# Row minima moved between stages, plain fp32 products in four groups, and half of the last chunk's masks added by VectorE

## The diff under test

More minima are taken in stage two: 40 of the 64 pairs there instead of 29. Of the third chunk (c = 2), 12 pairs are taken in stage two instead of 5; of the fourth, 6 pairs in the loop of chunk 1 instead of 1, and 10 in that of chunk 2 instead of 15. Plain fp32 products are used in all of group 6, on every second step of group 4, and on 22 steps of group 5. Loads of pens are issued by a rule (`pens_wanted`) in place of a table. The first least values are spread one tile earlier in chunk 0 (tile 12), and some small steps move. In the last chunk, the masks of 8 of 16 pairs are loaded as pens and added by VectorE; the accumulating DMA adds the other 8. GpSimd lifts 12 tiles of that chunk, on other places.

```diff
@@ POOL_TILES
-        3: tuple(t for t in range(TILES) if t % 5 in (2, 4)),
+        3: tuple(t for t in range(TILES) if t % 4 == 3 or t % 8 == 2),
@@ tasks
     BACK_TASKS = {
-        2: chunk_tasks(0, (0, 1)),
-        3: chunk_tasks(0, (2, 3)),
-        4: chunk_tasks(0, (4, 5)) + chunk_tasks(1, range(5)),
-        5: chunk_tasks(1, (5,)) + chunk_tasks(0, (6, 7)) + chunk_tasks(1, (6, 7)),
-        6: chunk_tasks(0, (8, 9)) + chunk_tasks(1, (8, 9)) + chunk_tasks(2, (0, 1)) + chunk_tasks(0, (10, 11)),
-        7: chunk_tasks(1, (10, 11)) + chunk_tasks(2, (2, 3, 4)),
+        2: chunk_tasks(0, range(4)),
+        3: chunk_tasks(0, (4, 5)),
+        4: chunk_tasks(1, range(6)) + chunk_tasks(0, (6,)),
+        5: chunk_tasks(0, (7,)) + chunk_tasks(1, (6, 7)) + chunk_tasks(0, (8, 9)) + chunk_tasks(1, (8, 9)),
+        6: chunk_tasks(2, range(10)) + chunk_tasks(0, (10, 11)) + chunk_tasks(1, (10, 11)),
+        7: chunk_tasks(2, (10, 11)) + chunk_tasks(0, (12, 13)) + chunk_tasks(1, (12, 13)),
     }
-    FIRST_TASKS = chunk_tasks(0, range(12, 16))
-    NEXT_TASKS = chunk_tasks(1, range(12, 16))
-    LATE_TASKS = {1: chunk_tasks(2, range(5, 16)) + chunk_tasks(3, (0,)), 2: chunk_tasks(3, range(1, 16))}
+    FIRST_TASKS = chunk_tasks(0, (14, 15))
+    NEXT_TASKS = chunk_tasks(1, (14, 15))
+    THIRD = 12
+    LATE_TASKS = {1: chunk_tasks(2, range(THIRD, 16)) + chunk_tasks(3, range(6)), 2: chunk_tasks(3, range(6, 16))}
     FOLD_STEPS = {
...
-        6: tuple(range(0, 24, 2)) + (27, 28, 29, 30),
-        7: (6, 7, 8, 11, 14, 15, 16, 19, 22, 23),
+        6: tuple(range(20)) + tuple(range(21, 29)),
+        7: (6, 7, 8, 11, 21, 22, 23, 24, 26, 27, 30, 31),
     }
+    HAND_PAIRS = tuple(range(0, PAIRS, 2))
+    USES = TASKS + chunk_tasks(CHUNKS - 1, HAND_PAIRS)
+    def pens_wanted(n, g, s):
+        while n < IN_FIRST - 1:
+            c, j = TASKS[n]
+            free = user_before(n) is None or folded_at(user_before(n)) <= (g, KP * (s + 1) - 2)
+            if not free or (2 * c + 1) * SLOTS + j // (KP // 2) >= g * SLOTS + s or folded_at(n)[0] > g + 1:
+                break
+            n += 1
+        return n
     def whole(g, k):
-        return g == GROUPS - 1
+        return g >= 6 or (4 <= g and k % 2 == 0) or (g == 5 and k >= 20)
@@ block.sync
-                    for _ in range(PENS_LOADED.get(g, (0,) * SLOTS)[s]):
+                    while n < pens_wanted(n, g, s):
                         load_pens(n)
                         n += 1
...
+            n = load_many_pens(IN_NEXT - n)
             sp.wait_ge(x1_ready, GROUPS)
...
             load_x1(0)
-            n = load_many_pens(IN_NEXT - n)
             n = load_many_pens(6)
             load_x1(1)
-            n = load_many_pens(6)
+            n = load_many_pens(len(LATE_TASKS[1]) - 6)
             write_rows(0)
             load_x1(2)
-            n = load_many_pens(3)
+            n = load_many_pens(4)
             write_rows(1)
...
@@ block.gpsimd
-                    add_mask(c, j)
+                    if c < JOINED or j not in HAND_PAIRS:
+                        add_mask(c, j)
@@ block.tensor
-                        if t == 12:
+                        if t == 11:
                             pe.wait_ge(values_ready, GROUPS)
                             pe.wait_ge(dst_ready, GROUPS)
                             turn_nearest(0, 1)
-                        if t == 13:
+                        if t == 12:
                             spread_least(1)
-                        if t == 27:
+                        if t == 25:
                             pe.wait_ge(shift_made, 2)
                             turn_nearest(1, 2)
-                        if t == 28:
+                        if t == 27:
                             spread_least(2)
@@ block.scalar
-                act.wait_ge(mask_added[t // 2], 16 * (c + 1))
+                if c == JOINED and t // 2 in HAND_PAIRS:
+                    act.wait_ge(hand_masked, 2 * HAND_PAIRS.index(t // 2) + t % 2 + 1)
+                else:
+                    act.wait_ge(mask_added[t // 2], 16 * (c + 1))
@@ block.vector
-            for _ in range(2):
-                take_both(n)
-                n += 1
             for t in range(16, 20):
                 lift(0, t)
             keep_dst(GROUPS - 1)
-            for _ in range(2):
+            for _ in FIRST_TASKS:
                 take_both(n)
                 n += 1
...
-            LATE_STEPS = {1: (7, 8, 10, 11, 13, 14, 16, 17, 19, 21, 22, 24),
-                          2: (0, 1, 3, 4, 6, 7, 9, 10, 12, 13, 15, 16, 18, 19, 21)}
+            LATE_STEPS = {1: (7, 8, 10, 11, 15, 17, 19, 21, 23, 25), 2: tuple(range(0, 20, 2))}
+            def add_pen(t):
+                n = len(TASKS) + HAND_PAIRS.index(t // 2)
+                dve.wait_ge(pens_in[pen_place(n)], 16 * use_of_place(n))
+                dve.wait_ge(lifted_vector, lifts_by("vector", JOINED, t))
+                nc.vector.tensor_tensor(score_tile(t), score_tile(t), pen_places[pen_place(n)][:, t % 2, :], ALU.add)\
+                    .then_inc(hand_masked, 1)
...
                     if t not in POOL_TILES[c]:
                         lift(c, t)
+                    if c == JOINED and t // 2 in HAND_PAIRS:
+                        add_pen(t)
```

More of the change, by code:

```diff
@@ L89, in build @@
     BACK_TASKS = {
-        2: chunk_tasks(0, (0, 1)),
-        3: chunk_tasks(0, (2, 3)),
-        4: chunk_tasks(0, (4, 5)) + chunk_tasks(1, range(5)),
-        5: chunk_tasks(1, (5,)) + chunk_tasks(0, (6, 7)) + chunk_tasks(1, (6, 7)),
-        6: chunk_tasks(0, (8, 9)) + chunk_tasks(1, (8, 9)) + chunk_tasks(2, (0, 1)) + chunk_tasks(0, (10, 11)),
-        7: chunk_tasks(1, (10, 11)) + chunk_tasks(2, (2, 3, 4)),
-    }
-    FIRST_TASKS = chunk_tasks(0, range(12, 16))
-    NEXT_TASKS = chunk_tasks(1, range(12, 16))
-    LATE_TASKS = {1: chunk_tasks(2, range(5, 16)) + chunk_tasks(3, (0,)), 2: chunk_tasks(3, range(1, 16))}
+        2: chunk_tasks(0, range(4)),
[4 more added lines that the diff above has]
+        7: chunk_tasks(2, (10, 11)) + chunk_tasks(0, (12, 13)) + chunk_tasks(1, (12, 13)),
+    }
+    FIRST_TASKS = chunk_tasks(0, (14, 15))
+    NEXT_TASKS = chunk_tasks(1, (14, 15))
+    THIRD = 12
+    LATE_TASKS = {1: chunk_tasks(2, range(THIRD, 16)) + chunk_tasks(3, range(6)), 2: chunk_tasks(3, range(6, 16))}
     TASKS = [task for g in range(2, GROUPS) for task in BACK_TASKS[g]]         + FIRST_TASKS + NEXT_TASKS + LATE_TASKS[1] + LATE_TASKS[2]
     FOLD_STEPS = {
[L102 to L105, removed]
-        6: tuple(range(0, 24, 2)) + (27, 28, 29, 30),
-        7: (6, 7, 8, 11, 14, 15, 16, 19, 22, 23),
+        2: (8, 11, 14, 17, 21, 24, 27, 30),
+        3: (21, 24, 27, 30),
+        4: tuple(range(2, 30, 2)),
+        5: (2, 4, 6, 8, 10, 12, 21, 22, 24, 25, 27, 28, 30, 31),
+        6: tuple(range(20)) + tuple(range(21, 29)),
+        7: (6, 7, 8, 11, 21, 22, 23, 24, 26, 27, 30, 31),
     }
@@ L117, in pen_place @@
             return 7
-        if n < IN_FIRST:
+        if n < IN_NEXT:
             return (0, 1, 4)[n % 3]
-        if n < IN_NEXT:
-            return (0, 1, 5, 6)[n % 4]
         return (2, 3, 0, 1, 5, 6)[(n - IN_NEXT) % 6]
@@ L130, in user_before, with folded_at @@
         return max((e for e in range(n) if pen_place(e) == pen_place(n)), default=None)
+    def folded_at(n):
+        for g in range(2, GROUPS):
+            if n < len(BACK_TASKS[g]):
+                return g, FOLD_STEPS[g][2 * n + 1]
+            n -= len(BACK_TASKS[g])
+        return GROUPS, 0
+    def pens_wanted(n, g, s):
[6 more added lines that the diff above has]
+        return n
     def lifts_by(engine, c, t):
@@ L326, in build @@
         lifted_pool = sem("lifted_pool")
+        hand_masked = sem("hand_masked")
         mask_added = [sem(f"mask_added{j}") for j in range(PAIRS)]
@@ L369, in load_pens @@
             def load_pens(n):
-                c, j = TASKS[n]
+                c, j = USES[n]
                 batch = (2 * c + 1) * SLOTS + j // (KP // 2)
                 sp.wait_ge(mask_out[batch % MASKS], (batch // MASKS + 1) * 32)
-                if user_before(n) is not None:
-                    sp.wait_ge(nearest_taken, 2 * (user_before(n) + 1))
+                before = user_before(n)
+                if before is not None and before >= len(TASKS):
+                    sp.wait_ge(hand_masked, 2 * (before - len(TASKS) + 1))
+                elif before is not None:
+                    sp.wait_ge(nearest_taken, 2 * (before + 1))
                 elif pen_place(n) in (2, 3, 4):
@@ L391, in _ @@
             load_x(0)
[L393 to L401, removed]
             n = 0
@@ L453, in _ @@
             load_x1(4)
+            n = load_many_pens(3)
             write_rows(3)
             load_x1(5)
+            n = load_many_pens(len(USES) - n)
             for i in range(4, GROUPS):
@@ L528, in _ @@
                     close_mask(g, k)
-                    if k == 11 and g > 0:
+                    if k == 9 and g > 0:
```

(40 more changed lines are left out.)

## The program it belongs to

```python
x_spec = jnp.einsum('nk,nc->kc', adj, x)                   # stage one
coefs  = jnp.exp(-evals * jnp.clip(t[0], 1e-8))[:, None]
x = layernorm(x + jnp.einsum('nk,kc->nc', adj, coefs * x_spec))   # stage two
Wh = x @ W
e = leaky_relu((Wh @ a[:128])[:, None] + (Wh @ a[128:])[None, :], 0.2)
e = where((adj > 0) | eye, e, -9e15)                       # stage three
out = layernorm(x + softmax(e, axis=1) @ Wh)
```

## The kernel as it stood

| | |
|---|---|
| Median of 3 runs | 828.44 us |
| Profiled execution: its own time | 830.96 us |
| Profiled execution: span | 829.2 us |
| Mean granted TensorE clock (share of full speed) | 0.975 |
| Busy share PE / PEld | 91% / 63% |
| Busy share VectorE (DVE) | 80% |
| Busy share ScalarE (ACT) | 73% |
| Busy share GpSimd (POOL) | 48% |
| HBM over the span | 235 GB/s |

### Profiler output for the unedited kernel

One profiled execution on the slowest core, in us unless ns is written; L12 is line 12 of the kernel. 1 busy time (PEld: TensorE's weight loads), 2 busy tenths in 40 slices (PEclk: granted clock), 3 DMA queues, 4 the chain that ended last, 5 costly groups with the idle time before them and its releaser, 6 DMA issues.

```text
span 829.2 us, 11105 instructions
## 1 busy us (share of the span) xinstructions
PE 754.2 (91%) x3374; PEld 521.3 (63%) x3374; DVE 667.0 (80%) x904; ACT 604.9 (73%) x900; POOL 401.6 (48%) x421
## 2 busy tenths in 40 slices
PE   4999999999999999999999999997478787689994
PEld 4788888888888888878787755443233432244441
DVE  5999999998765868698999799887779949999702
ACT  5788888877787878777777668785268874777674
POOL 1000000005564656578777779411595756589900
PEclk9999999999999999999999999999779999989997
DMA  8999999996888989889899939995599998899993
GB/s 330 417 414 416 416 416 417 416 410 238 264 300 284 325 259 335 270 309 329 289 352 300 303 100 271 280 255 139 143 288 297 297 302 250 222 267 287 287 285 91
DMA packets 100230, 246.07 MB, mean 297 GB/s; under 512 B 5810, under 2 KB 59220, under 8 KB 83796
## 3 DMA queue, kind: packets, MB, share of 16 engines
q1 hardware_dynamic: 90624, 178.28, 59.9%
q0 software_dynamic: 9216, 67.11, 29.7%
q10 hardware_dynamic: 340, 0.08, 0.0%
HBM read 174.15 MB, written 20.97 MB: 235 GB/s over the span
## 4 chain that ended last, share of the span: by engine, by line
PE 49%; DMA 12%; DVE 11%; POOL 11%; issue 11%; ACT 4%; SPq 1%; DVEq 0%; POOLq 0%; ACTq 0%
PE ps L563 21%; PE ps L605 12%; PE ps L701 7%; PE ps L732 5%; DMA late_rows<-mask_dram 5%; DMA mask_dram<-mask 3%; DMA pens<-mask_dram 3%; DVE nearest L1147 3%; POOL mask L492 3%; POOL turned L489 3%; DVE ps L1154 2%; POOL work L522 2%; POOL work L515 1%; DVE late_rows L1096 1%; DVE adjT_low L997 1%
## 5 line engine op out<-in xcount | busy, mean ns | idle before, releaser
L489 POOL TENSOR_SCALAR turned<-adjT_high 128x512 f32<-128x512 f32 x112 | 83.1, 742 | 267.0 <-ACT adjT_high L914 254.7
L997 DVE TENSOR_TENSOR adjT_low<-ps,adjT_high 128x512 fp32r<-128x512 f32 x224 | 149.1, 683 | 51.5 <-ACT adjT_high L914 50.9
L914 ACT ACTIVATE adjT_high<-ps 128x512 fp32r<-128x512 f32 x224 | 131.4, 597 | 55.0 <-PE ps L701 53.0
L997 DVE TENSOR_TENSOR split_low<-work,split_high 128x1024 fp32r<-128x1024 f32 x128 | 156.1, 1225 | 17.2 <-ACT split_high L800 6.3
L800 ACT ACTIVATE split_high<-work 128x1024 fp32r<-128x1024 f32 x128 | 135.4, 1062 | 34.5 <-PE ps L563 26.8
L701 PE MATMUL ps<-ident,work 128*128 128x128 f32 x1024 | 152.9, 272 | 0.0
L701 PEld LDWEIGHTS ps<-ident,work 128*128 128x128 f32 x1024 | 126.6, 140 | 41.7 <-issue 15.8
L732 PE MATMUL ps<-work,values 128*128 128x512 f32 x256 | 119.5, 615 | 27.7 <-ACT work L890 27.5
L732 PE MATMUL ps<-late_rows,values 128*128 128x512 f32 x256 | 116.4, 611 | 7.6 <-ACT late_rows L890 7.6
L492 POOL TENSOR_SCALAR mask<-turned 128x512 int8<-128x512 f32 x128 | 110.8, 866 | 10.6
L605 PE MATMUL ps<-adjT_high,split_high 128*128 128x512 f32 x224 | 107.1, 478 | 4.5 <-DVE adjT_low L997 4.4
(11 more groups left out here) (116 smaller groups left out, 1187.1 us busy)
## 6 DMA issues: line engine op xcount, KB each, us to landing
work<-in_adj SPq DMA_DIRECT2D x64, 1024.0 KB, 11.8
work<-in_adj SPq DMA_DIRECT2D x32, 2048.0 KB, 9.2
work<-mask_dram POOLq DMA_DIRECT2D x32, 1024.0 KB, 10.3
late_rows<-mask_dram POOLq DMA_DIRECT2D x32, 1024.0 KB, 10.3
mask_dram<-mask SPq DMA_DIRECT2D x64, 256.0 KB, 7.1
pens<-mask_dram SPq DMA_DIRECT2D x27, 256.0 KB, 4.0
turned_pens<-mask_dram SPq DMA_DIRECT2D x27, 256.0 KB, 3.9
nearest_pens<-mask_dram SPq DMA_DIRECT2D x10, 256.0 KB, 6.4
```

Source lines behind the costliest of these rows:

```text
L489: nc.gpsimd.tensor_scalar(clipped, turned_part(g, k), TINY, 0.0, ALU.min, ALU.max)\
L914: nc.scalar.activation(part[:, k % 4, :], ps[:, k % 4, :], ACT.Copy)\
L997: return nc.vector.tensor_tensor(low, whole, high.bitcast(fp32), ALU.subtract)
```

## Expected

TensorE, with VectorE close behind, was taken to bound most of stage two, and chains of VectorE minima, GpSimd and the masks' DMA stage three. 828.4 + 9 - 6 - 11 - 6 = 814 us, range 802 to 828 us.

## Measured

The edit cost 3.1% of the run time.

The changed kernel takes 853.23 us (median of 3 runs, 852.3 to 856.76) against 828.44 us: a ratio of 1.031, with a 95% interval of 1.0258 to 1.0362. It is slower by about 3%.

What follows compares the result with a forecast made beforehand.

Steps and rivals of the forecast that it cites:

- Plain products cost 9 us in stage two: Stage two, groups 4 to 6: seventy more plain steps give TensorE 12 us more, about 3 us hidden: +9 us.
- Half of eight late minima go: 6 us less in chunk 0: Stage three, 559.04 to 570.07 us: chunk 1's eight minima hold up chunk 0's last shifts; half go: 6 us gained.
- Ten fewer minima on the chain: 11 us less between the shifts of chunks 1 and 3: Stage three, 682.34 to 726.39 us: ten fewer VectorE minima of chunk 3, 13 us, of which 11 counted.
- Half of the accumulating DMAs gone: 6 us less behind the last shift: Stage three, chunk 3: half the accumulating DMAs become VectorE additions, shrinking a 22.58 us wait; about 6 us gained.
- The strongest way to the other side: 12 us paid in stage two, group 7 slower, stage three gains 4, 3, 3 us: about 833 us; slower 0.14.

## Afterwards

### Why the forecast of 814 us was wrong

The kernel was forecast to fall from 828.4 to 814 us and it rose to 853.2 us. The main cause is one pause: in the last chunk TensorE stood still for 25.0 us, nearly the whole 25.8 us by which the profiled span grew.

How it comes about: at tile 12 of the last chunk TensorE turns the second attended sum of the chunk before, into a bank from which VectorE must have read the first sum. VectorE reads it in the finish of the first sum (it scales the sum and takes the statistics of its rows), which VectorE's program has behind its loop over all 32 tiles of the last chunk. Before the change that loop held only lifts and ended at 766.6 us, and VectorE then waited 3.5 us for TensorE. The change put 16 additions of masks into it, and it ended at 804.5 us, while TensorE came to the turn at 781 us. With the additions left in and the finish moved inside the loop, the pause was gone and the time was 0.9938 of the kernel before (0.9898 to 0.9978). With the additions given back to the DMA it was 0.9893 (0.9861 to 0.9925). So it took both to make the pause: the additions in the loop, and the finish that stands behind them all.

Why the loop was so long: 16 additions of 1.23 us would be 20 us, but they took 38.6 us (four groups of four in the trace: 8.1, 10.2, 10.2 and 10.1 us), and up to 5.69 us for one. When the additions read one operand from PSUM (the shift in place of the masks, so eight pairs' masks are left out), all sixteen took 1.22 to 1.23 us, the pause shrank from 25.0 to 10.1 us and the ratio from 1.031 to 1.0129. So about 15 us of the pause come from additions held up while GpSimd lifts tiles. The Trainium skill, in "SBUF — State Buffer", section "Who interferes with whom", says that a VectorE instruction with two SBUF inputs contends with a GpSimd instruction that reads SBUF, and that one with at most one SBUF input, outside the two-port performance modes, doesn't. These two runs agree: 5.69 us at most against 1.23 us.

The terms of the forecast, one by one:

- *Plain products cost 9 us in stage two* (70 steps at 0.17 us, less 3 us that VectorE hid). Right: the last transpose came 8.3 us later. The plain products alone in the kernel before moved it by 7.6 us, and there the whole time rose by 0.54%.
- *Half of eight late minima go: 6 us less in chunk 0.* Wrong: this stretch grew by 2.8 us. The minima went, but the two pairs ahead of them were waited for (9.4 us on VectorE): their loads stood in the SyncE queue behind the write of the last mask. Before the change only one pair's load stood there; it was issued at 522.6 us, 8.5 us after the last transpose, and took 16.1 us to land. After the change the first of two was issued at 534.0 us, 11.6 us after the last transpose, and took 22.1 us, to 556 us. With these loads ahead of the write they landed in 3.2 and 6.2 us, the stretch took 70.5 us (592.8 - 522.3), 3.7 us less than before the change, and the ratio fell from 1.031 to 1.0199. The size of this loss differs between executions: with the additions given back to the DMA and the loads still behind the write, the first took 14.9 us in the profiled execution, and the stretch was 70.5 us as well. The step that failed was to count the operations of VectorE without following the queue that feeds them.
- *Ten fewer minima on the chain: 11 us less between the shifts of chunks 1 and 3.* Right: 13.4 us less, 10.7 of them between the shifts of chunks 2 and 3, where those minima lie.
- *Half of the accumulating DMAs gone: 6 us less behind the last shift.* This decided it: 28.1 us more. The forecast named VectorE's additions but gave them no time, and didn't ask what stands behind them in VectorE's order and who waits for it. Even the gain was not there: with the order put right the stretch took 91.2 us, without the additions 90.5 us, before the change 87.6 us. TensorE was busy 59.78 of the 60 us from 740 to 800 us before the change, so faster masks had nothing to fill there:

```profile
740.00:800.00 60.00, 59.78 (x147) 26.48 (x145) 42.11 (x54) 41.24 (x43) 46.29 (x32) 1.00 1.04 287
```

So the step that failed is this last term: it took the additions on VectorE for free, where they put off the finish that TensorE waited for, and cost 28.1 us in this stretch instead of gaining 6.

The strongest way to the other side that the forecast gave (833 us) looked for the loss in stage two and in the accumulating DMAs of chunks 1 and 2. It lay in neither: stage two cost about what was forecast, and between the shifts of chunks 1 and 3 the change gained. Its terms with a number (12 us more, 10 us less) add up to 830.4 us; the rest, for a slower group 7, had none.

### What to carry to other kernels

When work is added to an engine with time to spare, look at what stands behind it in that engine's program and which other engine waits for it: the price is the pause at that wait, not the share of busy time. A short step that a neighbour waits for belongs ahead of a long run of work that it doesn't need. A load that is moved earlier gains only if nothing slower stands ahead of it in its queue.

### What the runs showed of the hardware

- A VectorE addition with both operands in SBUF, 1.23 us alone, was held for 5.65 us while GpSimd did two lifts one after the other (788.97 to 793.91 us): it was not let in between the two. Lifts by VectorE, with one operand in SBUF and one in PSUM, took 1.27 to 1.28 us throughout that loop.
- A 25 us pause costs TensorE more than itself: the granted clock, at full speed (2.4 GHz) before it, was 0.57 on the mean from 781 to 801 us and 0.74 in the next 20 us. In windows of 4 us it was 0.50, its lower level of 1.2 GHz, from 787 to 811 us. The first 12 matmul instructions of `attend` behind the pause took 7.51 us, against 12.18 us for 28 at full clock: 2.3 us more than at full clock, as an estimate (7.51 - 12 x 12.18 / 28).
